# Splitting short weight rows once in a wide layout, and a new order on DVE at the ends of four units

### What is the reference?

```python
# layer L, for each of 4 sequences; C = 144, FF = 576, 16 heads of 9
h = modulate(layernorm(x), shift, scale)
qkv = h @ W_qkv + b_qkv                       # (layer 2 also normalises q and k)
x = x + gate * (softmax(q k^T / 3) v @ W_proj + b_proj)
h = modulate(layernorm(x), shift2, scale2)
# layers 0 and 2: one MLP; layer 1: four experts, the best two mixed per token
x = x + gate2 * (gelu(h @ W1 + b1) @ W2 + b2)
# at the end
U, _ = qr(P)                                  # P is 144 x 64
z = x @ U
x = x + (z @ expm(A(cond)) - z) @ U.T
```

### What does the change do?

One wide split, spread by transfers, and a new order on DVE.

Seven of the nine sets (W1 of layers 0 and 2, W_qkv of layer 1, and the four experts) are loaded once into a tile of 128 partitions and 522 columns, split there by four DVE operations at (0, 1), and spread to the slots by transfers. W_qkv of layers 0 and 2 are still cut as before, the latter now at (3, 2). The loads of layer 2's W_qkv and projection move to unit 1 in the queue. In the units whose MLP has four experts (u = 5 to 8), the last heads' maxima come earlier in group 6, and in group 7 the input's cut comes after the maxima of the odd heads. Units 5 to 8 have 4 instead of 6 filling matmuls ahead of the maxima's transposes, and in unit 8 POOL's `gated_mlp` comes one group later.

```diff
-    CUTS = [(0, None), (0, 0), (1, None), (1, 0), (1, 1), (1, 2), (1, 3), (2, None), (2, 0)]
-    CUT_AT = {(0, 1): 1, (0, 2): 2, (0, 4): 3, (1, 2): 4, (1, 5): 5, (2, 2): 6, (2, 5): 7, (3, 2): 8}
+    CUTS = [(0, None), (2, None)]
+    CUT_AT = {(3, 2): 1}
+    SPLITS = [(0, 0), (1, None), (1, 0), (2, 0)]
+    SPLIT_AT = (0, 1)
+    ZC = 8
+    ZW = [72, 54, 4 * 72, 72]
+    ZB = [16, 12, 4 * 16, 16]
+    BW = FF // 16
...
-        done = ((0, 0, 0, 0), (0, 0, 0, 1), (0, 1, 1, 2))[n]
+        alone = mlp_end(u) > 3 and g > NE + 1
+        done = ((0, 0, 0, 0), (0, 1, 1, 1) if alone else (0, 0, 0, 1), (0, 1, 1, 2))[n]
...
-            return {"s": {}, "t3": 6 if u == B + 1 else 2, "nm": 6, "proj": 2}
+            return {"s": {}, "t3": 6 if u == B + 1 else 2, "nm": 4, "proj": 2}
...
+            def load_splits():
+
+                sp.wait_ge(z_zero, 1)
+                weights = (t["w1"][0][0], t["qkv"][1], t["w1_all"], t["w1"][2][0])
+                biases = (t["b1"][0][0], t["b_qkv"][1], t["b1_all"], t["b1"][2][0])
+                for k in range(4):
+                    at, n, row, rows = sum(ZW[:k]), ZW[k], sum(ZB[:k]), ZB[k]
+                    if k == 2:
+                        load(z_in, Zw[:, at:at + n].rearrange("p (e c) -> p e c", e=NE),
+                             weights[k][:, P:C, :].rearrange("e r (h c) -> (r h) e c", h=ZC))
+                        load(z_in, Zw[row:row + rows, sum(ZW):], biases[k].rearrange("e (q c) -> (e q) c", c=BW))
+                    else:
+                        load(z_in, Zw[:, at:at + n], weights[k][P:C, :].rearrange("r (h c) -> (r h) c", h=ZC))
+                        load(z_in, Zw[row:row + rows, sum(ZW):], biases[k].rearrange("(q c) -> q c", c=BW))
+
+            def spread_split(k):
+
+                L, e = SPLITS[k]
+                at, n, row, rows = sum(ZW[:k]), ZW[k], sum(ZB[:k]), ZB[k]
+                for slot in range(SLOTS):
+                    part = (0, 1, 2, 0, 1, 0)[slot]
+                    to = slice(slot * CR, slot * CR + CR)
+                    if L == 1 and e is not None:
+                        for i in range(NE):
+                            load(split_in[k], W1S[L][to, i, :].rearrange("r (h c) -> r h c", h=ZC),
+                                 Zp[:, part, at + i * 72:at + i * 72 + 72])
+                    else:
+                        dst = WqkvS[to, L, :] if e is None else W1S[L][to, e, :]
+                        load(split_in[k], dst.rearrange("r (h c) -> r h c", h=ZC), Zp[:, part, at:at + n])
+                for part in range(3):
+                    to = slice(SR + part, SR + part + 1)
+                    dst = WqkvS[to, L, :] if e is None else W1S[L][to, :, :].rearrange("r e f -> r (e f)")
+                    load(split_in[k], dst, Zp[row:row + rows, part, sum(ZW):])
...
             stack_part(1, 2)
-            load_short(1)
-            load_short(2)
+            load_splits()
             load_mlp(0)
...
             store_parts(2)
-            load_short(3)
             stack_parts(2)
-            load_qkv(2)
-            load_projection(2)
+            sp.wait_ge(z_cut, 1)
+            spread_split(0)
+            spread_split(1)
...
-                for c in {0: (4, 5), 1: (6, 7), 2: (8,)}.get(u, ()):
-                    load_short(c)
+                if u == 1:
+                    load_short(1)
                 if u + 1 < NU:
                     load_maxima(u + 1)
...
                 if u + 3 < NU:
                     store_parts(u + 3)
                     stack_parts(u + 3)
+                if u == 0:
+                    spread_split(2)
+                if u == 1:
+                    load_qkv(2)
+                    load_projection(2)
+                if u == 2:
+                    spread_split(3)
...
-                    if u < NU and g == GATED_AT[1] and EXPERTS[u // B] == 1:
+                    if u < NU and g == GATED_AT[1] + several(u) and EXPERTS[u // B] == 1:
                         gated_mlp(u)
...
+            def split_weights():
+
+                dve.wait_ge(z_in, 16 * 2 * 4)
+                link(nc.vector.tensor_copy(Zp[:, 0, :], Zw[:, :]))
+                link(nc.vector.tensor_tensor(Zw[:, :], Zw[:, :], Zp[:, 0, :], ALU.subtract))
+                link(nc.vector.tensor_copy(Zp[:, 1, :], Zw[:, :]))
+                nc.vector.tensor_tensor(Zp[:, 2, :], Zw[:, :], Zp[:, 1, :], ALU.subtract).then_inc(z_cut, 1)
...
-                    if g == H // 2 - 1 and u + 3 < NU:
+                    if g == H // 2 - 1 and u + 3 < NU and not several(u):
                         cut_input(u + 3)
                     for i in range(3):
...
+                        if i == 0 and g == H // 2 - 1 and u + 3 < NU and several(u):
+                            cut_input(u + 3)
...
                     if (u, g) in CUT_AT:
                         cut_weights(CUT_AT[u, g])
+                    if (u, g) == SPLIT_AT:
+                        split_weights()
```

More of the change, by code:

```diff
@@ L329, in cond_sequence_kernel @@
         W1S = [sb(f"W1S_{L}", [SR + 3, EXPERTS[L], FF], BF16) for L in range(NL)]
-        WF = sb("WF", [SR + 3, 2, FF])
-        cut1 = sb("cut1", [SR + 3, FF], BF16)
-        cut2 = sb("cut2", [SR + 3, FF])
+        WF = sb("WF", [SR + 3, 2, 3 * C])
+        Zw = sb("Zw", [P, sum(ZW) + BW])
+        Zp = sb("Zp", [P, 3, sum(ZW) + BW], BF16)
+        cut1 = sb("cut1", [SR + 3, 3 * C], BF16)
+        cut2 = sb("cut2", [SR + 3, 3 * C])
         W2 = [sb(f"W2_{L}", [P, EXPERTS[L], FC + 1, C]) for L in range(NL)]
@@ L392, in cond_sequence_kernel @@
         M = Wqkv[:, :, :].rearrange("p l n -> p (l n)")[:, 0:B * C].rearrange("p (b c) -> p b c", b=B)
-        Mr = WF[0:CR, 0, :].rearrange("p (b c) -> p b c", b=B)
+        Mr = WF[0:CR, :, :].rearrange("p i c -> p (i c)")[:, 0:B * C].rearrange("p (b c) -> p b c", b=B)
         xT, xTr = hT, hF[0:CR]
@@ L429, in cond_sequence_kernel @@
         wf_in = [sem(f"wf_in{i}") for i in range(2)]
+        z_zero = sem("z_zero")
+        z_in = sem("z_in")
+        z_cut = sem("z_cut")
+        split_in = [sem(f"split_in{k}") for k in range(4)]
         w_cut = sem("w_cut")
@@ L744, in _ @@
             link(nc.gpsimd.memset(mone[:, :], -1.0))
+            nc.gpsimd.memset(Zw[:, sum(ZW):], 0.0).then_inc(z_zero, 1)
+            pool.wait_ge(z_zero, 1)
             def value_tile(i):
@@ L1797, in qk_of @@
                             pe.wait_ge(hs_done, u + 1)
-                            pe.wait_ge(w_cut, CUTS.index((L, None)) + 1)
+                            if L == 1:
+                                pe.wait_ge(split_in[1], 16 * 9)
+                            else:
+                                pe.wait_ge(w_cut, CUTS.index((L, None)) + 1)
                         last = mm(d[0:c, (k - lo) * T:(k - lo + 1) * T], WqkvS[:, L, k * c:(k + 1) * c], hS[:, :],
@@ L2073, in fc1 @@
                         if u % B == 0:
-                            pe.wait_ge(w_cut, CUTS.index((L, EXPERTS[L] - 1)) + 1)
+                            k = SPLITS.index((L, 0))
+                            pe.wait_ge(split_in[k], 16 * (3 + SLOTS * EXPERTS[L]))
                     last = mm(o, W1S[L][:, e, c * P:c * P + rows], h2S[:, :], start=False, stop=True)
@@ L2209, in build @@
     t["b2"] = [[aps["L0_cond_b_fc2"]], [aps["L1_cond_b2"][e] for e in range(4)], [aps["L2_cond_b2"]]]
+    t["w1_all"], t["b1_all"] = aps["L1_cond_w1"], aps["L1_cond_b1"]
     t["w_gate"] = aps["L1_cond_w_gate"]
```

### What does the profiler show before the change?

One profiled execution on the slowest core, in us unless ns is written; L12 is line 12 of the kernel. 1 busy time (PEld: TensorE's weight loads), 2 busy tenths in 40 slices (PEclk: granted clock), 3 DMA queues, 4 the chain that ended last, 5 costly groups with the idle time before them and its releaser, 6 DMA issues.

```text
span 623.6 us, 12203 instructions
## 1 busy us (share of the span) xinstructions
PE 498.8 (80%) x4052; PEld 335.5 (54%) x4052; DVE 436.0 (70%) x1397; ACT 321.3 (52%) x461; POOL 279.9 (45%) x662
## 2 busy tenths in 40 slices
PE   7687777776887688799688878968996887798886
PEld 5453254454564455567456545645674554555554
DVE  7756788788788787864765875686867577655452
ACT  2445536336246355278458727764874284363521
POOL 4540667667467666635425452454436253110100
PEclk9875689789688988789799959988998799998999
DMA  6637337112002011020000110020002002000000
GB/s 175 171 88 220 83 86 209 43 31 67 16 22 68 1 45 44 8 70 12 1 2 2 38 49 2 2 68 21 1 9 78 2 2 73 15 2 2 1 11 28
DMA packets 47519, 29.11 MB, mean 47 GB/s; under 512 B 6036, under 2 KB 45534, under 8 KB 47332
## 3 DMA queue, kind: packets, MB, share of 16 engines
q1 hardware_dynamic: 46486, 27.90, 16.0%
q10 hardware_dynamic: 972, 0.44, 0.3%
HBM read 22.28 MB, written 5.94 MB: 45 GB/s over the span
## 4 chain that ended last, share of the span: by engine, by line
DVE 32%; PE 30%; POOL 18%; issue 14%; ACT 3%; DMA 1%; SPq 1%; POOLq 0%; DVEq 0%; ACTq 0%
PE D L2093 4%; PE A L2070 4%; PE O L1896 3%; DVE Pt L1364 3%; POOL qsc L859 3%; DVE vb L1501 3%; DVE sc L1325 3%; POOL qsc L864 2%; DVE nm L1315 2%; POOL rstd L809 2%; PE D L1793 2%; POOL qsc L863 2%; DVE xh L1249 2%; PE D L2106 2%; POOL qsc L865 2%
## 5 line engine op out<-in xcount | busy, mean ns | idle before, releaser
L1096 ACT ACTIVATE PT<-A 128x1024 f32<-128x1024 f32 x96 | 98.2, 1023 | 55.5 <-PE A L1882 54.9
L1717 PE MATMUL D<-ident 128*128 128x128 f32 x512 | 84.9, 325 | 20.7 <-DVE nm L1315 20.3
L999 ACT CAST sc<-D 128x512 bf16<-128x512 f32 x96 | 56.1, 585 | 75.9 <-PE D L1844 71.4
L1717 PEld LDWEIGHTS D<-ident 128*128 128x128 f32 x512 | 75.6, 231 | 33.3 <-DVE nm L1315 24.2
L857 POOL TENSOR_SCALAR qsc<-vb 64x1 f32<-64x1 f32 x64 | 19.2, 300 | 149.3 <-DVE vb L1501 149.3
L1315 DVE TENSOR_REDUCE nm<-D 128x2 bf16<-128x512 f32 x96 | 66.0, 692 | 15.7 <-PE D L1844 12.2
L2070 PE MATMUL A<-h2T,W 128*128 128x256 f32 (+1 forms) x240 | 73.8, 399 | 1.5 <-ACT G L1031 1.4
L1844 PE MATMUL D<-KS,QS 54*128 54x256 bf16 x352 | 37.2, 290 | 36.5 <-DVE nm L1315 28.4
L1896 PE MATMUL O<-PT,V 128*32 128x256 f32 x768 | 64.4, 458 | 1.0 <-ACT PT L1096 0.5
L1364 DVE SCALAR_TENSOR_TENSOR Pt<-vb,qsc,Pt 64x143 f32<-64x143 f32 (+31 forms) x64 | 34.5, 538 | 32.2 <-POOL qsc L866 32.0
L809 POOL TENSOR_TENSOR rstd<-ve,mhalf 128x2 f32<-128x2 f32 x24 | 16.8, 699 | 77.8 <-DVE ve L1241 77.8
(11 more groups left out here) (284 smaller groups left out, 1034.0 us busy)
## 6 DMA issues: line engine op xcount, KB each, us to landing
parts_scratch<-parts SPq DMA_DIRECT2D x36, 144.0 KB
QS<-parts_scratch SPq DMA_DIRECT2D x144, 36.0 KB
KS<-parts_scratch SPq DMA_DIRECT2D x132, 36.0 KB
W<-in_L_cond_w_dram SPq DMA_DIRECT2D x10, 288.0 KB
gates<-gates_scratch SPq DMA_DIRECT2D x3, 576.0 KB, 6.4
W<-in_L_cond_W_dram SPq DMA_DIRECT2D x1, 1134.0 KB
WF<-in_L_cond_w_dram SPq DMA_DIRECT2D x5, 216.0 KB
x<-in_x_dram SPq DMA_DIRECT2D x4, 144.0 KB, 3.7
```

Of the source, the lines that this page charges most:

```text
L999: release(nc.scalar.copy(sc[:, h // 2, :, :], D(name)[:, :].rearrange("p (n k) -> p n k", n=NT)), name)
L1096: release(nc.scalar.activation(PT[:, n % NPT, :, :], A(name)[:, :, :], ACT.Exp, scale=SCALE), name)
L1717: mm(into, ident[:, :], ident[:, :], start=True, stop=True)
```

### What were the times without the change?

| | |
|---|---|
| median of 3 runs | 628.94 us (628.24 to 630.02) |
| profiled execution | 626.47 us, its span 623.6 us |
| PE busy | 498.8 us (80%) |
| DVE busy | 436.0 us (70%) |
| ACT busy | 321.3 us (52%) |
| POOL busy | 279.9 us (45%) |
| chain that ended last | DVE 32%, PE 30%, POOL 18%, issue 14% |

### What was predicted before the run?

The prediction took a POOL-DVE chain of Householder steps to bound the first four units, and odd maxima behind the input's cut to delay four-expert units; 6.4, 1.8 and 6 us made 14, less 1, giving 616 us, range 608 to 623.

### What happened to the run time?

Change in run time: -1.6%.

The kernel after takes 619.28 us (median of 4 runs, 617.84 to 621.84); the kernel before, in runs beside it, 629.48 us. The ratio is 0.984, with a 95% interval of 0.981 to 0.988, so about 10 us less. The prediction was 616 us, range 608 to 623.

What follows compares the result with a forecast made beforehand.

Steps and rivals of the forecast that it cites:

- The cuts' cost: Householder steps, first four units: a weight cut on DVE lengthens POOL's operations, 5.32 us against 3.74 us, about 1.6 us each.
- four cuts at 1.6 us: Cuts at groups (0,4), (1,2), (1,5) and (2,2) are taken away, saving 6.4 us.
- the fifth, at (2,5): This cut, with its centring, is on the chain for 3.4 us; moving it to (3,2) gives about 1.8 us.
- The step at (3,2): It receives the cut from (2,5), replacing a shorter one, and lengthens by about 0.6 us.
- the splits' 8.2 us: First four units: 6.4 us from four cuts taken away and 1.8 us from the cut moved to (3,2).
- the unlikely other side: Second unit: 27 spread transfers hold SyncE's queue, PE starts units late, ending at about 632 us; chance of slower 0.04.
- the order, 6 us expected: Four-expert units: maxima fill the wait for hF and PV matmuls leave the path; 1.5 us a unit, 6 us in all.
- the 0.9 us behind it: Four-expert units: the Pt update starts 0.9 us after POOL had its factor; that delay goes.
- the sum of 14 us less 1: Whole kernel: the savings sum to 14 us, with 1 us left for waits that take over.

### Why the total was right and its parts were not

**The main cause.** The change takes about 10 us off because in the four-expert units DVE does the odd heads' maxima while it would wait for the input, and cuts the input after that. With the new order alone, and no split, the kernel took 617.51 us beside 627.45 us for the kernel before, as much as the whole change gains; with nothing but that swap of cut and maxima it took 619.1 us. The splits alone took 629.03 us: nothing gained.

**The cuts' cost was read rightly, and too low.** The prediction said that a weight cut on DVE, though hidden behind POOL's part of a Householder step, makes POOL's operations longer, by 1.6 us a cut. POOL's stretch in the step of group (1,2) went from 5.32 us with the cut to 3.42 us without. POOL's first product (`qsc,phalf`), which took 1.06 or 1.07 us beside a cut, took 0.56 us. The timeline of the kernel before shows how (start, us, engine, line, what):

```profile
101.44 1.07 POOL L859 TENSOR_TENSOR qsc<-qsc,phalf 64x1 f32<-64x1 f32 x1
...
102.03 0.44 DVE L1199 CAST cut<-WF 99x576 bf16<-99x576 f32 x1
...
102.50 0.82 DVE L1200 SCALAR_TENSOR_TENSOR cut<-cut,level,WF 99x576 f32<-99x576 bf16 x1
102.58 0.78 POOL L860 TENSOR_TENSOR qsc<-qsc 64x1 f32<-64x1 f32 x1
...
103.36 0.46 DVE L1201 CAST cut<-cut 99x576 bf16<-99x576 f32 x1
103.44 0.41 POOL L862 TENSOR_TENSOR heads<-vb,qsc 64x1 f32<-64x1 f32 x1
103.85 0.82 DVE L1202 SCALAR_TENSOR_TENSOR W1S<-cut,level 99x576 bf16<-99x576 bf16 x1
103.96 0.88 POOL L863 TENSOR_SCALAR qsc<-qsc,heads 64x1 f32<-64x1 f32 x1
```

Each of these four POOL operations ends 0.03 to 0.17 us after the DVE operation beside it, and without the cut they take 0.56, 0.18, 0.18 and 0.30 us. The Trainium skill, in "SBUF — State Buffer" under "Who interferes with whom", says that a DVE instruction with two SBUF inputs contends with a GpSimd instruction that reads SBUF, and that casts can enter a mode that does too. By that rule two-input products and casts of the cut would hold POOL up, and the trace agrees with it.

For the splits the prediction summed 8.2 us: four cuts at 1.6 us, and 1.8 us for the fifth, at (2,5), which moves to (3,2). With the spread transfers issued in units 2 to 4, so that nothing took the saving back, the first four units were 11.6 us shorter than before (213.30 against 224.91 us). From the start of one Householder step to the next, the four cuts were worth 1.9 to 2.1 us each, 7.9 us in all, and the one at (2,5) 2.6 us. The step at (3,2), which was to grow by 0.6 us, did not (6.96 us before, 6.89 us then). The remaining 1 us came in smaller pieces at other steps.

**The step that failed: the splits' 8.2 us were booked as reaching the end.** The prediction named the danger, that the 27 spread transfers of the second unit hold SyncE's queue ahead of the next maxima rows (`nmT`, which PE needs for the next unit's scores), but as the unlikely other side, with a time of 632 us. It happened. SyncE's queue goes in program order; each spread transfer took it 0.64 us, 17.3 us in all, and the maxima rows that were ready at 126.45 us left at 137.58 us. PE waited 8.9 us for them, and unit 2 ended 1.0 us later than before. With the same transfers issued where the queue was idle, unit 2 took 41.1 us in place of 51.5, and the whole kernel 606.68 us, 20.8 us less than before. In "Perfetto Trace Analysis", under "What "DMA-bound" means", the Trainium skill lists an issuing sequencer whose track is solid with DMA slices as a bound of its own, and says that its window is descriptor generation and not data movement. The trace agrees: the queue was solid from 113.3 to 138.9 us while the 16 DMA engines were busy for 15% of the time between 113 and 139 us.

**The term that was too small: the order, 6 us expected, 9.9 us measured.** The mechanism was right as far as it went, but the prediction spread 1.5 us evenly over four units. By the rows that add each unit's projection, with the order alone units 5, 6, 7 and 8 shorten by 0.4, 2.2, 0.8 and 6.2 us: all that goes beyond the forecast came in unit 8. In unit 5 the gain is bounded by POOL: with the maxima out of the way, DVE's update waits for POOL's factor, so at that place only the 0.9 us behind it could go. In unit 8 three things met. First, the odd maxima stood behind the cut, and PE's queue behind the maxima. DVE had waited 2.06 us for the input before the cut began; this is its row in DVE's timeline of the kernel before:

```profile
481.67 2.08 DVE L1199 CAST cut<-hF 96x256 bf16<-96x256 f32 x1 [2.06 <-ACT hF L938]
```

and this the chain that ended last, in the same kernel at the end of unit 8 (start, us, what):

```profile
481.67 2.09 DVE cut L1199
...
486.32 0.71 DVE nm L1327
...
487.43 1.81 PE O L1896 x14
489.24 1.06 PE D L1793 x2
...
491.58 0.85 PE D L1717 x4
492.44 1.05 PE D L2106 x8
```

PE reaches the projection (L2106) 5.4 us after the maxima are done, having first the matmuls of PV, two of the next unit's products and its filling. In the kernel after, PE starts on these at 480.1 us, while DVE cuts, and has done them at 483.8 us; the projection follows DVE's oT at once:

```profile
483.70 0.44 DVE ob L1414
484.14 0.02 issue
484.16 0.46 DVE oT L1418
484.62 0.04 issue
484.66 1.25 PE D L2177 x8
```

Second, the cut's cast there took 2.09 us in place of the usual 0.3 us, since POOL's `gated_mlp` ran beside it for 1.9 us; one group later it meets no cut. Third, PE's clock. The granted clock, the share of full speed that PE was allowed, was 0.50 (its level of 1.2 GHz) in the kernel before from 481.68 to 492.44 us: while PE worked until 484.6 us, while it stood idle for 2.6 us, and through the 29 matmuls from 487.17 us on. These took 5.27 us, and from the projection on the granted clock was 1.00 (2.4 GHz). In the kernel after, the same 29 matmuls took 3.67 us at a mean granted clock of 0.82, and with the order alone 3.12 us at 1.00. They were 1.6 to 2.2 us shorter than before, so up to that much of unit 8's gain lies in the clock, for which the prediction had no term.

With the swap of cut and maxima alone, and a cast of the cut still at 2.13 us, unit 8 was 4.1 us shorter than before; with the full order, 6.2 us. Which of the order's other pieces gives the further 2.1 us was not tested one by one.

So the sum of 14 us less 1 came near the measured 10 us because two errors partly cancelled: the splits gave 0 in place of 8.2, and the order 9.9 in place of 6. That the time came out near 616 us was luck, and no proof of the parts.

### What carries over to other kernels?

When work moves from a compute engine into transfers, add up what the issuing queue does between two of its deadlines, number of transfers times the issue time of one, and compare it with the gap that the trace before shows; put bulk transfers where that queue is idle. An operation hidden behind another engine can still lengthen that engine's work, so compare the same step with and without it. Where an engine waits for an input, let it do work first that others wait for: what counts is the queue behind that work, which may be longer than the work itself.

### What did the runs show of the hardware that was not expected?

A spread transfer of 18 KB from a 128-partition tile into 16 partitions took SyncE 0.64 us to issue (24 in 15.43 us), and one of 4.5 KB with a bias row 0.62 us (three in 1.87 us), while the stacking transfers of 36 KB took about 0.35 us (six in 2.11 us): the issue time did not follow the bytes. The sum for the queue can't be made from sizes.

POOL's `qsc` operations were not alone in suffering beside another engine: the reverse is seen too, a cast of 96x256 on DVE taking 2.08 us beside POOL's `gated_mlp` and 0.28 us in the kernel after.
